# A four-layer graph network: weight slices begun between the loads of x, and the scatters of the first and second half of the fills moved apart

**Trace summary.** One profiled execution on the slowest core, in us unless ns is written; L12 is line 12 of the kernel. 1 busy time (PEld: TensorE's weight loads), 2 busy tenths in 40 slices (PEclk: granted clock), 3 DMA queues, 4 the chain that ended last, 5 costly groups with the idle time before them and its releaser, 6 DMA issues.

```text
span 2306.2 us, 32953 instructions
## 1 busy us (share of the span) xinstructions
PE 1442.8 (63%) x7450; PEld 963.7 (42%) x7451; DVE 1130.3 (49%) x2967; ACT 594.9 (26%) x1667; POOL 1440.0 (62%) x1645
## 2 busy tenths in 40 slices
PE   3776989998918677777787645554545443334343
PEld 2332444544404556566665434333333333233232
DVE  7888123312137476667667666555555422222222
ACT  1776000000000333333333245444444100000000
POOL 6000047776470577777777677777777777777775
PEclk7888999999959888988889867667666665655656
DMA  1000031000315533333333322222222222222221
GB/s 34 0 0 10 13 24 11 8 4 2 6 22 51 121 92 111 110 94 111 111 110 93 111 61 80 80 78 79 79 80 80 72 57 55 56 56 56 56 56 46
DMA packets 144797, 137.09 MB, mean 59 GB/s; under 512 B 98987, under 2 KB 116501, under 8 KB 141563
## 3 DMA queue, kind: packets, MB, share of 16 engines
q0 software_dynamic: 43264, 79.81, 13.5%
q1 hardware_dynamic: 101435, 56.15, 10.2%
HBM read 90.44 MB, written 45.45 MB: 59 GB/s over the span
## 4 chain that ended last, share of the span: by engine, by line
POOL 47%; issue 18%; PE 15%; ACT 5%; DMA 5%; DVE 4%; another core or an unknown queue 3%; ACTq 1%; POOLq 1%; SPq 0%; DVEq 0%
POOL adj L1113 42%; PE acc L1456 9%; ACT adj L1857 4%; PE acc L1729 3%; DMA adj<-table,adj 2%; DMA node_rep<-in_L_gnn_weight_dram 2%; POOL node_rep L1059 1%; POOL edges L1070 1%; POOL node_rep L1063 1%; POOL gw L1214 1%; PE acc L1343 1%; ACTq L1850 1%; DVE adj L2801 0%; ACT adj L1916 0%
## 5 line engine op out<-in xcount | busy, mean ns | idle before, releaser
L1113 POOL DMA_INDIRECT adj<-table,adj x788 | 750.8, 953 | 244.2 <-issue 232.8
L1729 PE MATMUL acc<-adj 128*128 x1672 | 324.7, 367 | 392.2 <-DMA adj<-table,adj 206.5
L1113 POOL DMA_INDIRECT adj<-tablex,adj x416 | 395.5, 951 | 200.3 <-issue 126.5
L1729 PEld LDWEIGHTS acc<-adj 128*128 128x128 f32 x1672 | 293.7, 269 | 445.8 <-issue 445.4
L1456 PE MATMUL acc<-adj,feat 128*128 (+1 forms) x2100 | 417.5, 360 | 24.6 <-issue 24.4
L1916 ACT ACTIVATE adj<-adj 128x128 f32<-128x128 f32 x810 | 258.0, 391 | 440.0 <-DMA adj<-tablex,adj 271.6
L1654 PE MATMUL acc<-adj 128*128 128x128 f32 x1664 | 246.3, 311 | 103.1 <-ACT adj L1916 80.4
L2146 DVE TENSOR_TENSOR adj<-acc,drel 128x768 f32<-128x768 f32 (+1 forms) x148 | 139.7, 946 | 334.1 <-PE acc L1729 333.6
L1654 PEld LDWEIGHTS acc<-adj 128*128 128x128 f32 x1664 | 231.9, 222 | 141.8 <-issue 141.6
L1456 PEld LDWEIGHTS acc<-adj,feat 128*128 (+1 forms) x2100 | 188.6, 99 | 241.7 <-issue 43.6
L1059 POOL TENSOR_TENSOR node_rep<-node_rep,compb 128x128 f32<-128x128 f32 x128 | 55.8, 436 | 326.6 <-DMA node_rep<-in_L_gnn_weight_dram 317.7
(11 more groups left out here) (437 smaller groups left out, 1616.7 us busy)
## 6 DMA issues: line engine op xcount, KB each, us to landing
table<-adj SPq DMA_DIRECT2D x24, 1024.0 KB, 4.1
table<-adj SPq DMA_DIRECT2D x25, 512.0 KB, 2.8
adj<-table,adj POOLq DMA_INDIRECT x790, 2.5
adj<-tablex,adj POOLq DMA_INDIRECT x416, 2.6
table<-adj SPq DMA_DIRECT2D x25, 64.0 KB
out_dram<-adj SPq DMA_DIRECT2D x24, 64.0 KB, 1.6
temp<-in_x_dram SPq DMA_DIRECT2D x4, 256.0 KB, 3.1
wrel<-node_rep SPq DMA_DIRECT2D x16, 64.0 KB
```

Of the source, the lines that this page charges most:

```text
L1113: pool.indirect_dma_start(ring[:, p_, 0:D], None, rows_, bass.IndirectOffsetOnAxis(ap=gidx[:, p_:p_ + 1], axis=0)).then_inc(msgs_in[third_ ...
L1729: last = nc.tensor.matmul(acc[:, bass.ds(blk[s], width)], hot[:, c, j, :], ring_flat[:, bass.ds(place[s], width)], start=False, stop=True, ...
```

**Starting point.**

- median of 3 runs: 2307.55 us (2303.91 to 2308.65)
- profiled execution, its span: 2307.87 us, 2306.2 us
- PE busy: 1442.8 us (63%)
- POOL busy: 1440.0 us (62%)
- DVE, ACT busy: 1130.3 us (49%), 594.9 us (26%)
- POOL's waits for the first matrices of a slice: 317.7 us in 12 waits, the longest 257.3 us
- PE busy, granted clock from 350 to 410 us: 60.00 of 60 us, 1.00
- PE busy, granted clock from 600 to 660 us: 31.34 of 60 us, 0.79
- PE busy, granted clock from 660 to 700 us: 15.90 of 40 us, 0.63

**Task.**

```python
# first: four plain layers, then the norm
for l in range(4):
    agg = segment_sum(x[src], dst)
    x = relu((x + agg) @ W1[l] + b1[l]) @ W2[l] + b2[l]
x = layernorm(x0 + x)
# second: mean over the edges of each of 8 kinds
out = x @ root + bias + sum_r mean_{j in N_r(i)} (x[j] @ W[r]);  x = layernorm(x + relu(out))
# third: 16 relations made from 8 bases
w_rel = (comp @ weight.reshape(8, 128 * 128)).reshape(16, 128, 128)
srcs = alphas[rels] * einsum('nd,rdo->rno', x, w_rel)[rels, src]
x = layernorm(x + relu(zeros.at[dst].add(srcs).at[dst].add((x @ update)[dst])))
# fourth: 8 gated relations
msg = einsum('ni,rio->rno', x, W)[rel, src] + bias_term[rel]
x = layernorm(x + relu(segment_sum(msg * sigmoid(gate), dst) + x @ loop_weight))
```

**Change tried.** Slices 0 to 3 are loaded and stored by SP between its loads of the chunks of x, and EARLY_SLICES gives the later ones new places; SP reads the peak before the loads of x and not behind them. POOL runs six slices, not two, ahead of its first lists. Of the 28 edge scatters, 8 lie between slice 13 and the first fills, 4 behind `pads`, and 16 behind the clearing of the last rows. The fills to `holes` of the first half come before slice 14, those to `loop_codes` before slice 15, and the second half's come last. In the last turn of the last network one gather counts on a semaphore of its own, and PE waits for the gathers of its two groups apart.

```diff
@@ -82,7 +82,7 @@
 SL = 8
 SLICES = D // SL
 SLOPS = 2 * BASES - 1
-EARLY_SLICES = (range(0, 4), range(4, 7), range(7, 16), ())
+EARLY_SLICES = (range(4, 9), range(9, 12), range(12, 16), ())
 
 FB = 16
 NA = -(-N // (2 * FB)) * 2 * FB
@@ -789,16 +789,31 @@
             sp.dma_start(b1c, g0b1.rearrange("l d -> d l")).then_inc(bias_in, 16)
             sp.dma_start(b2c, g0b2.rearrange("l d -> d l")).then_inc(bias_in, 16)
 
+            hold(sp, peak_set, 1)
+            peak_sp = load_peak(mybir.EngineType.SP)
+            sp.sem_inc(slice_out, 1)
             sp.wait_ge(flushed, WINDOWS + FBANKS)
-            for c in range(2, CH - 1):
+
+            def x_chunk(c):
+
                 if c >= 4:
                     sp.wait_ge(xt_ps, c - 1)
                 sp.dma_start(unc[:, c % 2, :, :], x[c * KB:(c + 1) * KB].rearrange("(b p) f -> p b f", p=P)).then_inc(xc_in[c % 2], 16)
-            sp.wait_ge(xpad_set, 1)
-            sp.dma_start(unc[0:LASTN, (CH - 1) % 2, 0, :], x[(BLOCKS - 1) * P:N]).then_inc(xc_in[(CH - 1) % 2], 16)
-            hold(sp, peak_set, 1)
-            peak_sp = load_peak(mybir.EngineType.SP)
-            sp.sem_inc(slice_out, 1)
+
+            def last_x_chunk():
+
+                sp.wait_ge(xpad_set, 1)
+                sp.dma_start(unc[0:LASTN, (CH - 1) % 2, 0, :], x[(BLOCKS - 1) * P:N]).then_inc(xc_in[(CH - 1) % 2], 16)
+
+            def basis(z):
+
+                sp.wait_ge(slice_step, z * SLOPS + 1)
+                sp.dma_start(sl_in, g2w[:, :, z * SL:(z + 1) * SL].rearrange("b d o -> d b o")).then_inc(basis_in, 16)
+
+            def mixed(z):
+
+                sp.wait_ge(slice_step, (z + 1) * SLOPS + 1)
+                sp.dma_start(wrel[:, :, z * SL:(z + 1) * SL].rearrange("r d o -> d r o"), sl_out).then_inc(slice_out, 16)
 
             def matrices(l):
 
@@ -811,14 +826,12 @@
                         sp.wait_ge(joined, l + 1)
                         sp.dma_start(table0.rearrange("(b p) f -> p b f", p=P), un[:, :, :]).then_inc(gtable_set, 16)
                     for z in (range(4 * l, 4 * l + 4) if general else EARLY_SLICES[l]):
-                        if z == 2 and not general:
+                        if z == 6 and not general:
                             sp.wait_ge(late_counted, LISTS_SET)
                             for g in range(KINDS_OF_LIST):
                                 sp.dma_start(by_place(holes[g]), no_hole.bitcast(I32).rearrange("p (h i) -> p h i", h=LISTS)).then_inc(ends_in, 16)
-                        sp.wait_ge(slice_step, z * SLOPS + 1)
-                        sp.dma_start(sl_in, g2w[:, :, z * SL:(z + 1) * SL].rearrange("b d o -> d b o")).then_inc(basis_in, 16)
-                        sp.wait_ge(slice_step, (z + 1) * SLOPS + 1)
-                        sp.dma_start(wrel[:, :, z * SL:(z + 1) * SL].rearrange("r d o -> d r o"), sl_out).then_inc(slice_out, 16)
+                        basis(z)
+                        mixed(z)
                     if l < LAYERS - 2:
                         sp.wait_ge(prep_ready, 2 * l + 2)
                         matrices(l + 1)
@@ -827,12 +840,28 @@
                         sp.dma_start(wmat, g0w2[l + 1:l + 2].rearrange("l d o -> (l d) o")).then_inc(wmat_in, 16)
                         sp.dma_start(wrow, g0b2[l + 1:l + 2].rearrange("l d -> (l d)").partition_broadcast(P)).then_inc(wmat_in, 16)
 
-            sp.wait_ge(xt_ps, CH - 1)
-            matrices(0)
             with sp.If(peak_sp > 0):
+                for c in range(2, CH - 1):
+                    x_chunk(c)
+                last_x_chunk()
+                sp.wait_ge(xt_ps, CH - 1)
+                matrices(0)
                 layers(True)
                 sp.wait_ge(ends_in, ENDS_IN + 16)
             with sp.Else():
+                x_chunk(2)
+                x_chunk(3)
+                basis(0)
+                for c in range(4, CH - 1):
+                    x_chunk(c)
+                    mixed(c - 4)
+                    basis(c - 3)
+                mixed(CH - 5)
+                basis(CH - 4)
+                last_x_chunk()
+                sp.wait_ge(xt_ps, CH - 1)
+                matrices(0)
+                mixed(CH - 4)
                 sp.dma_start(eighths[0:TILES - 1, :].rearrange("t e -> (t e)"), bass.AP(dst.tensor, dst.offset, [[P // 16, (TILES - 1) * (P // 8)], [1, 1]])
                              ).then_inc(ends_in, 16)
                 layers(False)
@@ -1112,7 +1141,7 @@
                         p_ = place_of(ph, u, c) + j
                         pool.indirect_dma_start(ring[:, p_, 0:D], None, rows_,
                                                 bass.IndirectOffsetOnAxis(ap=gidx[:, p_:p_ + 1], axis=0)
-                                                ).then_inc(msgs_in[third_of(ph, u)][c], 16)
+                                                ).then_inc(msgs_in[third_of(ph, u)][2 if ph == 3 and u.last() and c == 1 and j == 0 else c], 16)
 
                 def body(u):
                     first = ph > 1 and isinstance(u.k, int) and u.num() <= 1
@@ -1172,11 +1201,14 @@
                 pool.wait_ge(pads_set, 7)
                 pool.sem_inc(key_pads, 1)
 
+            def last_rows_cleared():
+                pool.wait_ge(low_free, 2)
+                nc.gpsimd.memset(xn[:, BLOCKS - 1, :], 0.0).then_inc(xpad_set, 1)
+
             def passes(general):
                 if general:
                     pads()
-                pool.wait_ge(low_free, 2)
-                nc.gpsimd.memset(xn[:, BLOCKS - 1, :], 0.0).then_inc(xpad_set, 1)
+                    last_rows_cleared()
                 for ph, table, idx, weight in ((1, table1, idx8, w1), (2, table2, tile16, w2), (3, table3, idx8, None)):
                     if general or ph == 1:
                         table_written(ph, general)
@@ -1216,42 +1248,55 @@
                 def emptied_tile(b):
                     return (LB + b) * TPT + EMPTY_AT
 
-                def filled(h):
-
-                    of_half = [(h * KINDS_OF_LIST + g, g) for g in range(KINDS_OF_LIST)]
-                    for b, g in of_half:
+                def holes_filled(h):
+
+                    for g in range(KINDS_OF_LIST):
+                        b = h * KINDS_OF_LIST + g
                         pool.indirect_dma_start(holes[g], bass.IndirectOffsetOnAxis(ap=slot_c[:, b:b + 1], axis=0), pairs[:, b, :].bitcast(I32), None
                                                 ).then_inc(edges_out, 16)
-                    for b, g in of_half:
+
+                def codes_filled(h):
+
+                    for g in range(KINDS_OF_LIST):
+                        b = h * KINDS_OF_LIST + g
                         pool.indirect_dma_start(loop_codes[g], bass.IndirectOffsetOnAxis(ap=node_i[:, b:b + 1], axis=0), found[:, b:b + 1], None
                                                 ).then_inc(loops_in, 16)
 
-                slices(0, 2)
+                slices(0, 6)
                 pool.wait_ge(late_counted, LISTS_SET)
                 pool.dma_start(edge_codes.rearrange("(p t) o -> p (t o)", p=P)[:, FROM_TILE:TILES], tile16[:, FROM_TILE:TILES]).then_inc(loops_in, 16)
                 for k, o in ((0, here_i), (1, behind_i)):
                     pool.dma_start(o, bass.AP(dst.tensor, dst.offset + emptied_tile(0) * P + k, [[1, P], [TPT * P, LN], [1, 1]])).then_inc(edges_in, 16)
+                slices(6, 7)
                 pool.wait_ge(ends_in, ENDS_IN + NONE_OUT)
                 pool.dma_start(firsts_b, first_list.partition_broadcast(P)).then_inc(edges_in, 16)
-                slices(2, 4)
+                slices(7, 9)
                 pool.wait_ge(late_counted, NODES_SET)
                 found_rows(lambda b: sixteen[:, b, :], lambda b: eighths, row_i)
-                slices(4, 7)
+                slices(9, 12)
                 pool.wait_ge(late_counted, EIGHTS_SET)
                 found_rows(lambda b: eight[:, b, :], lambda b: dst[0:E // 8 * 8].rearrange("(r e) -> r e", e=8), row_i)
-                for n in range(SWAPPED // 4):
-                    edges_part(n)
-                slices(7, 9)
+                slices(12, 13)
                 pool.wait_ge(late_counted, HOLES_SET)
                 pool.wait_ge(loops_in, (LISTED + 2 * LN) * 16)
                 found_rows(lambda b: found[:, b:b + 1], lambda b: edge_codes, row_i)
+                slices(13, 14)
+                edges_part(0)
+                edges_part(1)
                 pool.wait_ge(loops_in, (LISTED + 3 * LN) * 16)
-                filled(0)
-                slices(9, 16)
+                holes_filled(0)
+                slices(14, 15)
+                codes_filled(0)
+                slices(15, 16)
                 pads()
+                edges_part(2)
+                last_rows_cleared()
+                for n in range(3, SWAPPED // 4):
+                    edges_part(n)
                 pool.wait_ge(edges_out, (SWAPPED + KINDS_OF_LIST) * 16)
                 pool.wait_ge(loops_in, (LISTED + 3 * LN + KINDS_OF_LIST) * 16)
-                filled(1)
```

(11 more changed lines are left out.)

**Estimate beforehand.** The prediction took PE's dense sums to bound the kernel up to about 600 us, then POOL's backlog to set the path in the last layer. 2307.5 - 51 - 3 - 1 = 2253 us, range 2243 to 2269 us.

**Effect.** The kernel now needs 1.6% less time.

The changed kernel takes 2269.73 us (median of 4 runs, 2268.56 to 2274.21) against 2308.1 us (2303.91 to 2309.36): a ratio of 0.984, 95% interval 0.9822 to 0.9859. The forecast was 2253 us, with a range of 2243 to 2269 us.

What follows compares the result with a forecast made beforehand.

Steps and rivals of the forecast that it cites:

- Main cause of the gain: PE's last layer: with POOL's backlog cut, its 52.8 us wait for DVE's carries shrinks to about 2 us, 51 us gained.
- The size of POOL's backlog: POOL before clearing the borders: four slices (48 us) and 20 scatters (26 us or more) leave; clearing possible at about 584 us.
- slack of some 20 us: POOL's clearing of the borders: some 20 us to spare, enough for one more slow load like the 27.27 us one.
- PE itself sets the earliest clearing: Last layer: space for the borders is free only after 54 of PE's 189 matmuls, at 605.7 us.
- a rest of about 2 us of waiting: PE's last layer: carries come at about 632 to 633 us, matmuls end at 631.35, leaving a gap of about 2 us.
- The step that failed: Last layer onward: PE's 189 matmuls still start at 595.42 us, and all that follows moves forward as it is.
- The clock: PE after its long idle: without that idle it should keep its clock, 3 us gained, an estimate.
- The split wait of the last turn: Last turn of the last network: PE waits for the gathers of its two groups apart, about 1 us gained.
- The feared delay of x: SP's loads of x: slow slice transfers stop PE's first layer some 60 to 70 us; about 2318 us; chance of slower 0.04.

**Why the prediction was wrong, point by point.**

The time was forecast as 2253 us, in a range up to 2269; it was 2269.73, against 2308.1 before. The direction and the main cause were right; 17 us of the gain went elsewhere.

- **Main cause of the gain, right.** PE stood 52.8 us in its last layer, waiting for the carries of the edge weights, because POOL's backlog let it clear the borders of the lists only at 657.84 us. In the changed kernel they are cleared at 612.15 us and the wait is gone. With the early slices alone, all scatters in their old order, PE's wait was 3.71 us and the kernel took 2269.99 us: a ratio of 0.9805 to the kernel before, which took 2315.44 us in that comparison; the whole change has 0.984, and the intervals meet. With the scatters moved alone it took 2284.17 us (ratio 0.9869).
- **The size of POOL's backlog, too cautious.** The prediction took 74 us off it, for four slices and 20 scatters, and let POOL come to the borders at about 584 us. POOL was done at about 556 us and waited 55.3 us for PE. One slice that had waited 27.27 us for its matrices behind the code scatters waits no more, since only one slice follows them now and its matrices are there already. The prediction also called its slack of some 20 us enough for one more such wait, which it was not; none came.
- **PE itself sets the earliest clearing, right.** The moment was worked out as 54 of 189 equal matmuls, 10.3 us after their start. It was 611.56 - 602.97 = 8.6 us, because some of the matmuls of these blocks are 64 columns wide and not 512. From the clearing to the carries the prediction took 26.3 us from the kernel before, and a rest of about 2 us of waiting. DVE had them after 23.6 us; PE turned them at 638.73 us, 26.6 us after the clearing, when it was done with its own matmuls, and did not wait.
- **The step that failed: PE would come to this place at the same time, and all behind it would move forward as it is.** PE came 7.55 us later, at 602.97 instead of 595.42 us, and from the carries to the first gather of the second network it took 92.57 instead of 82.20 us: 17.9 us together, about what the forecast lacks (16.7 us). Both losses are gaps after the scatters into `loop_codes`: 17.6 us (6.30 + 11.32) after the first half, where it had been 8.8 us (6.31 + 2.44), and after the second half 36 us for the last 81 matmuls, which had taken 12.6 us. With the entries of `loop_codes` 256 bytes apart instead of 4, as many and as small, the changed kernel took 2229.43 us (ratio 0.9627) and these gaps were gone. Such gaps stood in the trace before, 16 us of them in the last layer, and a slice that waited 27.27 us; the prediction used the slow load only as slack and did not ask what made it slow, nor what would stand in its place after the move.
- **Where the second half's hold-up went.** Its scatters now run up to 681.8 us, while PE works through its last sums without a pause, and what follows them falls into the last 81 matmuls: 23.4 us lost. In the kernel before they ran up to 692.2 us, PE stood in its 52.8 us gap during a part of them, and what followed fell on 96 earlier matmuls, which took 31.0 us where they take 20.9 now: 10 us lost. Why it costs more in the new place is not shown. How much PE stands in such a stretch differs from kernel to kernel (about 9 to 23 us), and by what was not settled.
- **The clock, right in size.** The first 24 matmuls behind the old gap took 7.93 us and take 5.34 us now: 2.6 us, where 3 were put in without a working. The prediction left out that new standing costs clock too: from 685 to 716 us the granted clock was 0.67.
- **The split wait of the last turn.** 1 us was put in for it, and no run isolates it. From the first gather to the end it is 2.5 us less (1537.4 against 1539.9), and that holds all else behind the first gather too.
- **The feared delay of x did not come.** The way to the other side was that the loads and stores of the early slices would hold up the loads of x. The last chunk of x is loaded at 277.28 us instead of 276.88.

**What to carry to other kernels.**

Look for an engine that is idle early and late with a later task, and find the first instruction of that task that others wait for. Moving the work that stands ahead of it into the idle time can free the stalled engine, up to where another release sets the bound. Then ask of every slow transfer what slowed it, before counting it as slack: when the order moves, the slow stretch moves with its cause and can fall on the engine that has just become busy. Small scattered results that land side by side in memory can be cheap to spread out: here 256 bytes an entry instead of 4 took the changed kernel from 2269.73 to 2229.43 us, about as much again as the change itself had brought.

**What the runs showed of the hardware.**

- Eleven scatters of 128 elements of 4 bytes, each into 512 neighbouring bytes, were followed by a stretch in which other transfers and PE were held up: it ended 22 to 44 us after the last of the eleven was issued. Most of these scatters themselves were issued every 1.28 us as usual. POOL waited 27.27 us for the matrices of a slice in the kernel before, and 32.01 us with the early slices alone, against 3.3 us for most slices. From 683 to 716 us of the changed kernel the DMA queues were busy for most of the time and moved 28 GB/s. With 256 bytes between the entries a 320 KB store in that stretch landed in 2.6 us.
- The Trainium skill, in "DMA: Bandwidth & Descriptors", section "Specifications", says that below 512 bytes a transfer is done as read-modify-write. No run here changed the size of a write. With the same 4 bytes an element and 256 bytes between them nothing was held up, so in this kernel the distance decided. The scatters to `holes`, 8 bytes each and 240 bytes apart by place, left no such gap behind them in the first half of the changed kernel, where a slice separates them from those to `loop_codes`.
- PE stands in these stretches although its operands are in SBUF and the profile shows no releaser. What it lacked no row shows. The profile's two instruction queues moved no packet from 683 to 716 us of the changed kernel, nor from 548 to 578, so a late fetch of instructions is not seen there; the cause stays open.
